# Feed-forward gate and up products by a seven-product 2x2 block scheme, on one core

### What does this kernel compute?

```python
x = layernorm(x + attention(x, wq, wk, wv, wo))      # window of 64 keys
Wg, Wu, Wd = (NF4_CODE[q] * absmax_of_its_block_of_64 for gate, up, down)
g = einsum('bsh,mh->bsm', x, Wg)                     # 2048 x 512 by 1792 x 512
u = einsum('bsh,mh->bsm', x, Wu)
h = silu(g) * u
x = layernorm(x + einsum('bsm,hm->bsh', h, Wd))      # 2048 x 1792 by 512 x 1792
```

### Which lines change?

Gate and up are each computed by seven products on 2x2 blocks (two halves of the 256 hidden rows of a group, two halves of 1024 tokens, two halves of the 512 inputs). There are 14 steps of 7 slots. A slot has one gate and one up product of six matmuls each, and then one of the eight down tiles of the step before (the eighth follows the seventh slot). PE's additions into one PSUM bank make some of the block sums; three partial results a step and kind are copied out by ACT and added by DVE.

The seven token factors of each half of the tokens are made once, stored to device memory by slot, and loaded back slot by slot in every second step. Weight chunks of gate and up are stored unsplit; the seven group factors are summed by POOL and split by ACT with DVE or POOL. 40 chunks are made during attention (3 of 4 of its steps where it was 2 of 3); the other 44 go to feed-forward slots, two in every three slots from slot 10. The first half of the tokens is turned in the last attention steps.

The diff, cut:

```diff
-MG, GC = 7, 6 * 512
-CHUNKS = 84
+MG, CW = 7, 256
+CHUNKS = 12 * MG
-MID_STEPS = [... n_ % 3 != 1 ...]
+MID_STEPS = [... n_ % 4 != 1 ...]
-LATE_STEPS = 22
+FFN_STEPS = 2 * MG
+def unit_of(s):
+    return (s + 1) // 2 % 2
+CHUNK_PLACE = {f_: SLOTS + 3 + (f_ - MID) * 3 // 2 for f_ in range(MID, CHUNKS)}
+X1_STEPS = range(STEPS - 5, STEPS - 1)
+X1_SLOTS = {STEPS - 1: (0, 1), STEPS: (2, 3), STEPS + 1: (4, 5, 6)}
+W_SLOTS = {STEPS: (0, 1, 2, 3), STEPS + 1: (4, 5, 6)}
...
SyncE:
+            def store_xf(u, slot):
+                sp.wait_ge(xf_lo, SLOTS * u + slot + 1)
+                sp.dma_start(xf_scr[u, slot], f32(xc[:, slot, :, :, :])...).then_inc(xf_stored[slot], 16)
+            def load_xf(s, slot):
+                sp.wait_ge(gu_product, product_count(s, slot, 1))
+                sp.wait_ge(xf_stored[slot], 32)
+                sp.dma_start(f32(xc[:, slot, :, :, :])..., xf_scr[unit_of(s + 1), slot]).then_inc(xf_loaded[slot], 16)
...
TensorE:
+            def gu(s, slot, kind):
+                m = s // 2
+                pe.wait_ge(*wgu_lo_counts(m, slot))
+                if s < 2:
+                    pe.wait_ge(xf_lo, SLOTS * s + slot + 1)
+                elif s % 2 == 1:
+                    pe.wait_ge(xf_loaded[slot], 16 * (s // 2))
...
+                if slot == 1 and s > 0:
+                    pe.wait_ge(gu_added, added_count(s - 1, C11, kind))
+                if slot in (2, 4, 5):
+                    pe.wait_ge(gu_kept, kept_count(s, (2, 4, 5).index(slot), kind))
+                if slot == 3 and s > 0:
+                    pe.wait_ge(gu_added, added_count(s - 1, C12, kind))
+                if slot == 6:
+                    pe.wait_ge(gu_added, added_count(s, C22, kind))
+                for k in range(2):
+                    for n, (st_, mv) in enumerate(PASSES):
+                        mm = nc.tensor.matmul(to, wgu[:, slot, st_, kind, k * P:(k + 1) * P], xc[:, slot, mv, k, :], ...)
+                mm.then_inc(gu_product, 1)
+            def down(s, t):
...
+                pe.wait_ge(hid_lo, split_count(s, C21 if t < 4 else C12))
+                if 8 * s + t >= 2:
+                    pe.wait_ge(out_added, 8 * s + t - 1)
...
+            for s in range(FFN_STEPS):
+                for i in range(SLOTS):
+                    for kind in range(2):
+                        gu(s, i, kind)
+                    if s == 0 and 1 <= i < 5:
+                        turn_x1(TT // 2 + 2 * i - 2)
+                        turn_x1(TT // 2 + 2 * i - 1)
+                    if s > 0:
+                        down(s - 1, i)
+                if s > 0:
+                    down(s - 1, 7)
...
ScalarE, in slot i of step s:
+                if s < FFN_STEPS and i in (0, 2, 4):
+                    for kind in range(2):
+                        keep_gu(s, i // 2, kind)
+                ... silu and the high part of the hidden values, one of four quarters each ...
+                f = PLACE_CHUNK.get(SLOTS * s + i)
+                if f is not None:
+                    pair_values(f)
+                    if f + 1 < CHUNKS:
+                        pack(f + 1)
VectorE, in slot i of step s:
+                if i == 0 and s > 0:
+                    if s > 1:
+                        add_down(s - 2, 6)
+                        add_down(s - 2, 7)
+                    combine_gu(s - 1, C12, 0)
+                    combine_gu(s - 1, C12, 1)
+                if i > 0 and s > 0:
+                    add_down(s - 1, i - 1)
+                ... combine_gu of C11 at i == 1, of C22 at i == 4; four multiply a step ...
+                f = PLACE_CHUNK.get(SLOTS * s + i - 1)
+                if f is not None:
+                    if f + 1 < CHUNKS:
+                        take_bits(f + 1)
+                    merge(f)
GpSimd:
+                if not is_down(f):
+                    tensor(split[:, 0, :], value, a, ALU.mult).then_inc(w_split_ready, 1)
+                    return
+            def sums_xf(u): ... four sums of 128 x 1024 ...
+            def sums_gu(m): ... three sums of 128 x 512, and a fourth in last_sum_gu ...
+            def split_gu(m, slot): ... the low part of slots 3 to 6 ...
+            def split_hid(s, quad): ... the low part of the hidden values ...
```

More of the change, by code:

```diff
@@ L233, in decoder_layer @@
-            late = expansion("_late", st, 2, 2, 2, 3, 3)
+            with ExitStack() as st_x:
+                x_block0 = sb("x_block0", [P, 2, 2, 2, 512], F32, st_x)
+                x_sum0 = sb("x_sum0", [P, 3, 2, 512], F32, st_x)
+            gate_sb = sb("gate_sb", [P, 2, 512], F32, st)
+            up_sb = sb("up_sb", [P, 4, 512], F32, st)
+            kept_sb = sb("kept_sb", [P, 2, 2, 512], F32, st)
+            late_pair = [sb("late_pair0", [P, 8, CW], F32, st)]
+            late_split = [sb(f"late_split{n}", [P, 2, CW], F32, st) for n in range(2)]
@@ new lines, in decoder_layer @@
+            late_u8 = sb("late_u8", [P, CW], U8, st)
+            late_absmax = [sb("late_absmax_sb0", [P, CW], F32, st)]
+            wgu = sb("wgu", [P, SLOTS, 2, 2, CW], F32R, st)
+            late_absmax.append(sb("late_absmax_sb1", [P, CW], F32, st))
+            with ExitStack() as st_x:
+                x_block1 = sb("x_block1", [P, 2, 2, 2, 512], F32, st_x)
+                x_sum1 = sb("x_sum1", [P, 3, 2, 512], F32, st_x)
+            late_pair.append(sb("late_pair1", [P, 8, CW], F32, st))
@@ new lines, in decoder_layer @@
+            w_block = sb("w_block", [P, 2, 4, CW], F32, st)
+            w_sum = sb("w_sum", [P, 2, 2, CW], F32, st)
+            wd = [sb("wd1", [P, 2, 4 * CW], F32R, st)]
+            wd.insert(0, sb("wd0", [P, 2, 4 * CW], F32R, st))
+            hid = sb("hid", [P, 2, 2, 1024], F32R, st)
+            late_bits = [sb(f"late_bits{n}", [P, 4, CW], U8, st) for n in range(2)]
+            late_code = [mask_sb[:, 2 * n:2 * n + 2, :].rearrange("p j m -> p (j m)").bitcast(I32) for n in range(2)]
+            late = dict(pair=late_pair, split=late_split, u8=[late_u8], code=late_code, bits=late_bits, absmax=late_absmax)
@@ new lines, in load_wd @@
+            def load_wd(m):
+                for signal, count in parked_until(12 * m + 11):
+                    sp.wait_ge(signal, count)
+                if m == 1:
+                    sp.wait_ge(xf_lo, 2 * SLOTS)
+                if m >= 2:
+                    sp.wait_ge(down_done, 16 * (m - 1))
+                sp.dma_start(f32(wd[m % 2][:, :, :]).rearrange("p s c -> p (s c)"),
+                             down_scr[:, m, :, :].rearrange("p s c -> p (s c)")).then_inc(wd_loaded[m % 2], 16)
@@ L642, in _ @@
                 load_codes(f)
-                load_absmax(f)
+            load_absmax(MID)
+            load_wd(0)
+            for slot in range(SLOTS):
+                store_xf(0, slot)
             for s in range(FFN_STEPS):
[L645 to L652, removed]
+                for i in range(SLOTS):
+                    g = SLOTS * s + i
+                    if s == 1:
+                        store_xf(1, i)
+                    if s % 2 == 0 and 2 <= s < FFN_STEPS:
+                        load_xf(s, i)
+                    if g in PLACE_CHUNK and PLACE_CHUNK[g] + 2 < CHUNKS:
+                        load_codes(PLACE_CHUNK[g] + 2)
+                    if g - 1 in PLACE_CHUNK and PLACE_CHUNK[g - 1] + 1 < CHUNKS:
+                        load_absmax(PLACE_CHUNK[g - 1] + 1)
+                    if g - 3 in PLACE_CHUNK:
+                        park(PLACE_CHUNK[g - 3])
+                    if s == 0 and i == SLOTS - 1 and MG > 1:
+                        load_w_block(1)
+                    if s >= 2 and s % 2 == 0 and i == SLOTS - 1 and s // 2 + 1 < MG:
+                        load_w_block(s // 2 + 1)
+                    if s % 2 == 1 and i == SLOTS - 1 and (s + 1) // 2 < MG:
+                        load_wd((s + 1) // 2)
             for n, (lo_, hi_) in enumerate(NORM_RANGES[FINAL:]):
                 if hi_ <= TT - 4:
-                    sp.wait_ge(out_normed, hi_ // 2)
-                    sp.wait_ge(out_normed_too, hi_ // 2)
+                    if n > 0:
+                        sp.wait_ge(out_normed, 2 * n)
+                    sp.wait_ge(out_normed_too, 4 + 2 * n)
                 else:
@@ L865, in _ @@
-            for s in range(FFN_STEPS + 1):
-                ffn(s)
+            def gu(s, slot, kind):
[5 more added lines that the diff above has]
+                    pe.wait_ge(xf_loaded[slot], 16 * (s // 2))
+                if s == 0:
+                    pe.wait_ge(pt_lo, 2 * STEPS)
+                    pe.wait_ge(max_found, 2 * STEPS)
+                    pe.wait_ge(o_lo, 2 * STEPS)
+                if slot == 0 and s > 0:
+                    pe.wait_ge(hid_ready if kind else silu_done, multiplied_count(s - 1, C21))
+                if slot == 1 and s > 0:
[6 more added lines that the diff above has]
+                    pe.wait_ge(gu_added, added_count(s, C22, kind))
+                to = GU_BANK[kind][BANK_OF[slot]]
```

(269 more changed lines are left out.)

388 lines of the change are left out of this document (183 added, 205 removed).

### What did one profiled run look like?

How to read it: one execution, slowest core, us unless ns; L and a number is a source line. 1 busy time by engine, 2 the same in 40 slices (tenths; PEclk the granted TensorE clock), 3 DMA queues, 4 the chain that set the end, 5 groups by cost and what they waited for, 6 DMA issues and landing times.

```text
span 1585.2 us, 25670 instructions
## 1 busy us (share of the span) xinstructions
PE 1556.6 (98%) x7792; PEld 1315.0 (83%) x7792; DVE 1155.9 (73%) x2663; ACT 1009.6 (64%) x2952; POOL 935.0 (59%) x978
## 2 busy tenths in 40 slices
PE   8999999999999999999999999999999999999997
PEld 6887888888888888888888888888888888888886
DVE  5535877787877788877778877777878777767536
ACT  5535877777777777877777877775545554554222
POOL 2645787887776787777787778672234333333212
PEclk9999999999999999999999999999999999999999
DMA  8887555655656656775655555463244242442202
GB/s 296 287 296 256 181 171 162 179 167 160 187 156 212 190 164 177 226 220 162 183 159 174 166 180 158 150 216 95 62 148 156 64 154 67 160 148 75 100 2 106
DMA packets 167593, 260.51 MB, mean 164 GB/s; under 512 B 15520, under 2 KB 124192, under 8 KB 167328
## 3 DMA queue, kind: packets, MB, share of 16 engines
q1 hardware_dynamic: 167456, 258.86, 51.7%
HBM read 169.67 MB, written 89.13 MB: 163 GB/s over the span
## 4 chain that ended last, share of the span: by engine, by line
PE 94%; DVE 2%; DMA 1%; POOL 1%; ACT 1%; issue 1%; SPq 0%; DVEq 0%; POOLq 0%; ACTq 0%
PE ps L696 23%; PE ps L763 21%; PE ps L841 19%; PE ps L860 9%; PE ps L674 6%; PE ps L744 5%; PE ps L711 5%; PE ps L731 3%; PE ps L713 2%; PE ps L780 0%; DVE acc L1135 0%; DMA wv_raw<-w_v 0%; POOL q_parts L1448 0%; DVE stats L1434 0%; DMA pair_value_mid<-xT 0%
## 5 line engine op out<-in xcount | busy, mean ns | idle before, releaser
L696 PE MATMUL ps<-xc,wc 128*128 128x512 f32 x1680 | 433.9, 395 | 3.7 <-ACT s_sb L871 3.3
L763 PE MATMUL ps<-wo_parts,o_parts 128*128 128x512 f32 x1536 | 371.8, 391 | 2.9 <-issue 2.9
L696 PEld LDWEIGHTS ps<-xc,wc 128*128 128x128 f32 x1680 | 305.1, 188 | 62.9 <-issue 5.1
L763 PEld LDWEIGHTS ps<-wo_parts,o_parts 128*128 128x128 f32 x1536 | 286.8, 188 | 64.7 <-issue 4.1
L841 PE MATMUL ps<-x_parts,ffn_w 128*128 128x512 f32 x1344 | 309.6, 389 | 0.0
L841 PEld LDWEIGHTS ps<-x_parts,ffn_w 128*128 128x128 f32 x1344 | 252.2, 188 | 52.2
L986 ACT ACTIVATE probs<-probs,neg_max 128x128 f32<-128x128 f32 x512 | 198.6, 392 | 50.7 <-DVE neg_max L1220 50.1
L1135 DVE TENSOR_TENSOR acc<-ps,acc 128x512 f32<-128x512 f32 x240 | 157.7, 681 | 64.8 <-PE ps L763 62.0
L1448 POOL TENSOR_TENSOR q_parts<-qk_raw,q_parts 128x512 fp32r<-128x512 f32 x128 | 176.1, 1381 | 17.2 <-ACT q_parts L871 17.1
L1448 POOL TENSOR_TENSOR pair_value_late<-pair_value_late,absmax_sb_late 128x256 f32<-128x256 f32 x49 | 36.2, 738 | 251.7 <-DVE pair_value_late L1205 251.7
L1448 POOL TENSOR_TENSOR wo_parts<-wo_raw,wo_parts 128x512 fp32r<-128x512 f32 x60 | 87.9, 1465 | 142.8 <-ACT wo_parts L871 142.8
(11 more groups left out here) (86 smaller groups left out, 2720.7 us busy)
## 6 DMA issues: line engine op xcount, KB each, us to landing
qk_scr<-c_sb SPq DMA_DIRECT2D x160, 256.0 KB, 3.6
qk_raw<-qk_scr SPq DMA_DIRECT2D x64, 640.0 KB, 4.4
v_parts<-v_scr SPq DMA_DIRECT2D x192, 128.0 KB, 2.9
ffn_w<-ffn_parts SPq DMA_DIRECT2D x21, 1024.0 KB, 8.8
w_raw<-w_units SPq DMA_DIRECT2D x40, 512.0 KB, 5.1
v_scr<-v_stage SPq DMA_DIRECT2D x32, 512.0 KB, 4.0
wo_raw<-w_o SPq DMA_DIRECT2D x60, 256.0 KB, 3.7
ffn_parts<-w_split_late SPq DMA_DIRECT2D x49, 256.0 KB, 2.7
```

Source lines behind the costliest of these rows:

```text
L696: mm = nc.tensor.matmul(to, wc[:, slot, s, k, :], xc[:, slot, m, k, :], start=(slot in (0, 1, 3) and k == 0 and n == 0), stop=(k == 1 and ...
L763: mm = nc.tensor.matmul(y_bank(n, tt), o_half(n, tt)[:, s, h, :], wo_parts[:, (HQ * gq + h) % WO_RING, m, :], start=(h == 0 and k == 0), s ...
```

### What were the times without the change?

| what | value |
|---|---|
| median of 3 runs | 1587.17 us |
| the profiled execution's own time | 1587.08 us |
| its span in the profile | 1585.2 us |
| TensorE (PE) busy over the span | 1556.6 us (98%) |
| VectorE (DVE) busy | 1155.9 us (73%) |
| ScalarE (ACT) busy | 1009.6 us (64%) |
| GpSimd (POOL) busy | 935.0 us (59%) |
| TensorE in the chain that ended last | 94% of the span |
| first feed-forward matmul starts | 1114.3 us |
| last gate and up matmul ends | about 1564 us |

### What did the forecast say?

TensorE was taken to bound the feed-forward, with VectorE slightly longer in woven steps: 1587 - 38 (fewer matmuls) + 15 (VectorE) + 4 (start) = 1568 us, range 1551 to 1586.

### Did it help?

The kernel now needs 3.9% more time.

The changed kernel takes 1648.57 us (median of 4 runs, 1645.74 to 1652.76); the kernel before took 1587.42 us beside it. The ratio is 1.0386, with a 95% interval of 1.0365 to 1.0407: 61 us slower, where 1568 us had been forecast.

What follows compares the result with a forecast made beforehand.

Steps and rivals of the forecast that it cites:

- 38 us off for 168 matmuls: Feed-forward, TensorE: gate and up go from 1344 to 1176 matmuls, so 168 x 0.226 = 38 us come off.
- 42 reloads of 1 MB: Feed-forward: token-factor reloads, 1 MB a slot in every second step, have a spare step to catch up and cost nothing.
- VectorE needs 31.5 us a step where TensorE needs 29.9: Full feed-forward steps with woven chunks: VectorE's work takes 31.5 us, TensorE's 132 matmuls 29.9 us.
- 14 had been taken: Full feed-forward step: VectorE's near 20 instructions for adds, block sums, products and weight splits take 14 us, chunks apart.
- 3.75 had been taken: Woven feed-forward steps: each chunk takes VectorE 3.75 us, so 4.67 chunks a step take 17.5 us.
- So VectorE gives back 15 us: Feed-forward: over 9.4 steps with woven chunks, VectorE's excess over TensorE gives back about 15 us.
- every matmul at 226 ns: Feed-forward: TensorE runs at full clock, 226 ns a matmul, so a full step of 132 takes 29.9 us.
- 4 us for the start, none for the end: Feed-forward start: token factors wait for the last norm, turns, sums and splits, 4 us more; no term for the end.
- The five chunks moved into attention fit: Attention: the five weight chunks moved there fit in its slack.
- The other side of the forecast: Feed-forward: dearer merging and bits, late adds stalling; 34.5 us a step, 8 at the start, 1600 us; slower given 0.08.
- 93% of a step: Full feed-forward step: ScalarE, with 16.9 us of chunks and about 11 us of copies, is near 93% busy.

### Why was the prediction wrong?

The forecast was 1587 - 38 + 15 + 4 = 1568 us; 1648.57 us was measured, outside its range. The main cause of the loss is the expansion of 44 weight chunks woven into steps 1 to 10 of the feed-forward: with these left out, and everything else as in the change but for where four of the seven weight groups are read from, the kernel took 1588.22 us, 60 us less, and steps 2 to 10 went from 36.2 to 29.9 us each. The rest of the loss is the new start and end, which by themselves use up the saved 38 us.

*38 us off for 168 matmuls.* Right: without chunks a step of 132 matmuls takes 29.9 us, to the tenth, for nine steps on end. The seven products, their block sums and the 42 reloads of 1 MB cost TensorE nothing there.

*VectorE needs 31.5 us a step where TensorE needs 29.9.* The demand was nearly right: in steps 2 to 10 VectorE is busy 286.3 us, 31.8 a step. With the chunks left out it is busy 130.9 us there, 14.5 a step where 14 had been taken; that leaves 3.8 us for each of the 41 chunks of these steps, where 3.75 had been taken. (The instruction times of a chunk add up to 4.07 us, but they overlap in the trace.)

*So VectorE gives back 15 us.* This step failed: it took the longest engine's sum as the length of a step. The steps took 36.2 us and gave back 56: TensorE was idle for 35 us of it, 28 of them waiting for VectorE's adds, and 21 are slower matmuls. An engine with no slack has to be fed without a gap, and here work goes round in a ring: VectorE masks bits, ScalarE makes pairs, VectorE merges, GpSimd scales and frees the buffer that ScalarE fills next, while each of the three runs in its order the adds, copies and sums that TensorE waits for. By the chain of waits a delay in the ring came back as a late add, and VectorE, busy 88%, had little room to catch up. VectorE's sum alone does not set the length either: with lighter merges and an earlier weight load it was busy 26.1 us a step, and the steps still took 32.1. Runs that took away one piece each show that no single piece is the cause. Of the 56 us, loading the next weight block ahead of its use won 15 us in those steps, merges cut from 1792 to 768 values a partition 29, both together 37; beyond both, half the pair values on ScalarE won another 10, or leaving out the reloads another 6. The stall for the weight block alone is harmless: without chunks GpSimd waits 45 us for it, and TensorE never.

*TensorE's clock* was not in the forecast, which took every matmul at 226 ns. Behind several gaps it ran at half speed: in the trace of the changed kernel the nine context matmuls behind a wait of 3.75 us took 2.90 us, and the same nine a step earlier 1.39 us. The granted clock in the stretch 1108 to 1124 us was 0.79. TensorE's busy time is 32 us above what its matmuls took before, 12 us above it with the chunks left out. The Trainium skill, TensorE: Matmul & The Clock Gate, section "What's actually happening", says that the engine's clock depends on how busy it is and has two levels, 1.2 and 2.4 GHz. The trace agrees: 2.90 to 1.39 is near two to one.

*4 us for the start, none for the end.* Both were mis-sized: 33 us up to the end of step 1, and 9 at the end. The chain of waits of the changed kernel at the start shows it (start, us, what):

```profile
1100.56 1.39 PE ps L898 x9
...
1108.33 3.75 issue
1112.08 2.90 PE ps L898 x9
1114.98 4.10 PE ps L917 x12
...
1120.31 1.55 DVE xc L1388 x2
...
1122.57 1.89 DVE wgu L1388 x3
...
1126.85 5.56 DVE xc L1388 x3
1132.41 1.21 DVE stats L1513 x2
...
1135.53 0.56 DVE acc L1530
...
1160.90 6.95 issue
1167.85 2.90 PE ps L1021 x6
```

The splits of token factors (xc) were put into VectorE's order ahead of the last attention splits, of the last statistics and of the norm of the second half, so the half that the next step needs comes later: five splits stand in front of the norm at 1135.5 us. TensorE never waits longer than 7 us at once, but it falls to half clock behind several of these gaps: the six down matmuls behind the wait at 1160.9 us took 2.90 us, later ones 1.36. The wait at 1160.9 us ends when GpSimd has made four sums of 128 x 1024 (2.4 to 3.4 us each) and only then the low parts of the hidden values that the first down tile needs; that it is this order and not another wait is read from the trace and was not tried alone. At the end the last step has eight tiles to add and norm, where it had four. The first of these adds stands in VectorE's order behind the last block sums, the last product and three statistics; TensorE waits 3.1 us for it (1618.3 to 1621.5 us), and the 18 matmuls behind the wait take 5.97 us, 332 ns each.

*The five chunks moved into attention fit.* Right: the 1345th of the 1536 output matmuls of attention starts at 1040.4 us, and before the change at 1039.8.

*The other side of the forecast,* dearer merges and stalls in the short slack, was put at 34.5 us a step and 8 us at the start, 1600 us. The mechanism it named, late adds in a short slack, is the one that came; 36.2 a step and 33 at the start is what it cost.

### What carries over to other kernels?

Where a helper engine's work comes near the length of a step, the step isn't as long as the longest sum: a 6% overload in the sums was 21% in time here, as several in-order engines pass buffers in a ring. Price woven work by asking what happens when one of its transfers is late, and load what an in-order engine will wait for well before its turn, or put nothing urgent behind it. On a kernel that keeps TensorE full, gaps cost more than their length (here 66 us more of idle time came with 32 us of slower matmuls); and a saving of 38 us can be lost to a longer start and end alone.

### What did the runs show of the hardware?

VectorE operations with both inputs in SBUF took longer when a GpSimd instruction ran beside them; those with one input in PSUM did not. In the kernel without chunks, the same line and shape, by form, 1170 to 1520 us:

```profile
L1560 DVE TENSOR_TENSOR up_sb<-up_sb,gate_sb 128x512 f32<-128x512 f32 x36 | 36.0, 999 | 0.0
...
L1560 DVE TENSOR_TENSOR up_sb<-ps,gate_sb 128x512 f32<-128x512 f32 x12 | 8.3, 691 | 15.9 <-ACT gate_sb L1247 15.9
```

The mean of 999 ns mixes two cases, which rows of that kernel's timeline show (start, us, instruction):

```profile
1203.14 1.29 POOL L1756 TENSOR_TENSOR hid<-up_sb,hid 128x512 fp32r<-128x512 f32 x1
...
1204.92 0.68 DVE L1560 TENSOR_TENSOR up_sb<-up_sb,gate_sb 128x512 f32<-128x512 f32 x1
...
1206.35 1.30 POOL L1756 TENSOR_TENSOR hid<-up_sb,hid 128x512 fp32r<-128x512 f32 x1 [1.92 <-ACT hid L1040]
...
1210.05 1.29 POOL L1756 TENSOR_TENSOR wgu<-w_block,wgu 128x512 fp32r<-128x512 f32 x1 [1.16 <-ACT wgu L1040]
...
1210.31 1.58 DVE L1560 TENSOR_TENSOR up_sb<-up_sb,gate_sb 128x512 f32<-128x512 f32 x1
...
1220.41 1.29 POOL L1756 TENSOR_TENSOR hid<-up_sb,hid 128x512 fp32r<-128x512 f32 x1 [9.07 <-ACT hid L1040]
...
1220.63 0.69 DVE L1560 TENSOR_TENSOR up_sb<-ps,gate_sb 128x512 f32<-128x512 f32 x1 [1.49 <-ACT gate_sb L1247]
```

Of the 36 multiplies with both inputs in SBUF, 19 had no GpSimd instruction beside them and took 680 to 685 ns; the other 17 took 1353 ns on average. The twelve with one input in PSUM took 690 to 692 ns, though GpSimd worked beside seven of them. The 1024-wide merges of the changed kernel behave the same way: 1341 ns on average for the 20 with no GpSimd instruction beside them, 2056 ns for the 24 with one. The Trainium skill, SBUF — State Buffer, section "Who interferes with whom", says that a VectorE instruction with two SBUF inputs contends with a GpSimd instruction that reads SBUF. The trace agrees, by these times; no run here took GpSimd's work away alone. So the mean time of such an instruction belongs to the stage it was read in.

ScalarE's instruction times overlap in the trace: in steps 2 to 10 of the changed kernel they add up to 245 us, and its busy time is 201 of 325 us, 62%. The forecast had added them up, to 93% of a step.
